# The division by the softmax sum done by ScalarE, one tile behind the exp, in a Perceiver layer

### Which function is being tuned?

```python
q = (x @ Wq).reshape(b, n, HEADS, DIM_HEAD).transpose(0, 2, 1, 3)
k = (context @ Wk).reshape(b, m, HEADS, DIM_HEAD).transpose(0, 2, 1, 3)
v = (context @ Wv).reshape(b, m, HEADS, DIM_HEAD).transpose(0, 2, 1, 3)
scores = jnp.einsum('bhnd,bhmd->bhnm', q, k) * scale
attn = jax.nn.softmax(scores, axis=-1)
out = jnp.einsum('bhnm,bhmd->bhnd', attn, v)
```

### What does the change do?

ScalarE multiplies the probabilities by the reciprocal of their sum. VectorE still makes the reciprocal.

```diff
 # ScalarE
+            def normalise(b, par, j):
+                act.wait_ge(rinv_ok, b * NJ + (j + 1))
+                act.activation(prob[:, par, j, :], prob[:, par, j, :], ACT.Copy, scale=rinv[:, par, j:j + 1]
+                               ).then_inc(prob_ok, 1)
...
                         exps(b + 1, 1 - par, min(t - 4, 3))
                     if fold and FOLD_AT < t <= FOLD_AT + NG_Q:
                         split_qp(pair + 1, t - FOLD_AT - 1)
+                    if more_n and t in (5, 6, 7, 9):
+                        normalise(b + 1, 1 - par, min(t - 5, 3))
                     if more_t and t == 7:
                         split_t(b + 2, 0, True)
                         split_t(b + 2, 1, True)
...
             split_t(1, 1, True)
+            normalise(0, 0, 0)
+            normalise(0, 0, 1)
             exps(0, 0, 2)
             take_q(1, (1,))
             exps(0, 0, 3)
+            normalise(0, 0, 2)
+            normalise(0, 0, 3)
 # VectorE
-            def normalise(b, par, j):
+            def invert(b, par, j):
                 dve.wait_ge(exp_ok, b * NJ + (j + 1))
                 dve.reciprocal(rinv[:, par, j:j + 1], rsum[:, par, j:j + 1]).then_inc(rinv_ok, 1)
-                dve.wait_ge(rinv_ok, b * NJ + (j + 1))
-                dve.tensor_scalar(prob[:, par, j, :], prob[:, par, j, :], rinv[:, par, j:j + 1], None,
-                                  ALU.mult).then_inc(prob_ok, 1)
...
-                            normalise(b + 1, 1 - par, min(t - 5, 3))
+                            invert(b + 1, 1 - par, min(t - 5, 3))
```

More of the change, by code:

```diff
@@ L890, in _ @@
                 if n in (NS - 3, NS - 2):
-                    normalise(0, 0, n - (NS - 3))
-            normalise(0, 0, 2)
-            normalise(0, 0, 3)
+                    invert(0, 0, n - (NS - 3))
+            invert(0, 0, 2)
+            invert(0, 0, 3)
             dve.wait_ge(q_out, 2 * NJ)
```

### What does the profiler show before the change?

How to read it: one execution, slowest core, us unless ns; L and a number is a source line. 1 busy time by engine, 2 the same in 40 slices (tenths; PEclk the granted TensorE clock), 3 DMA queues, 4 the chain that set the end, 5 groups by cost and what they waited for, 6 DMA issues and landing times.

```text
span 933.5 us, 14251 instructions
## 1 busy us (share of the span) xinstructions
PE 860.1 (92%) x4846; PEld 743.1 (80%) x4850; DVE 610.9 (65%) x1447; ACT 452.2 (48%) x668; POOL 299.6 (32%) x182
## 2 busy tenths in 40 slices
PE   5889999999999999999999999999999998788864
PEld 2869888988998899889888989898989876655652
DVE  6457665766476648565856584658564677789774
ACT  3434553545354536363635363635453554446633
POOL 3532325232523352435233432433342341101100
PEclk9989999999999999999999999999999999799987
DMA  7131322222122222222222222312222320000000
GB/s 233 36 97 46 96 63 80 64 78 78 62 79 61 80 61 80 61 80 67 73 70 86 68 66 74 85 55 82 60 88 71 128 77 1 1 1 11 12 6 17
DMA packets 51229, 61.50 MB, mean 66 GB/s; under 512 B 2800, under 2 KB 50176, under 8 KB 51200
## 3 DMA queue, kind: packets, MB, share of 16 engines
q1 hardware_dynamic: 51200, 61.13, 21.6%
HBM read 60.07 MB, written 1.05 MB: 65 GB/s over the span
## 4 chain that ended last, share of the span: by engine, by line
PE 72%; issue 14%; DVE 9%; ACT 4%; POOL 0%; DMA 0%; DVEq 0%; POOLq 0%; ACTq 0%
PE bank L1184 30%; PE bank L1209 27%; PE bank L1195 8%; PE bank L1220 2%; DVE pt_lo L763 2%; ACT prob L536 1%; PE bank L1165 1%; DVE prob L757 1%; PE bank L1274 1%; DVE qp_lo L787 1%; DVE prob L743 1%; PE bank L1363 1%; ACT qp_hi L542 1%; DVE prob L1046 0%; DVE prob L927 0%
## 5 line engine op out<-in xcount | busy, mean ns | idle before, releaser
L553 ACT ACTIVATE pt_hi<-bank 128x512 fp32r<-128x512 f32 (+1 forms) x208 | 124.4, 598 | 355.3 <-PE bank L1195 355.3
L743 DVE TENSOR_SCALAR_CACHE_REDUCE prob<-bank 128x402 f32<-128x402 f32 (+1 forms) x256 | 146.0, 575 | 143.7 <-PE bank L1184 143.3
L414 POOL TENSOR_TENSOR cn_lo<-raw_n,cn_hi 128x1024 fp32r<-128x1024 f32 x64 | 132.2, 2066 | 271.4 <-ACT cn_hi L532 271.4
L763 DVE TENSOR_TENSOR pt_lo<-bank,pt_hi 128x512 fp32r<-128x512 f32 (+1 forms) x208 | 143.0, 688 | 114.7 <-ACT pt_hi L553 114.6
L1209 PE MATMUL bank<-pt_hi,cn_hi 128*128 128x512 f32 (+1 forms) x416 | 183.1, 440 | 18.1 <-DVE pt_lo L763 17.9
L407 POOL TENSOR_TENSOR ct_lo<-raw_t,ct_hi 128x804 fp32r<-128x804 f32 x64 | 113.1, 1779 | 176.3 <-ACT ct_hi L524 175.8
L1209 PE MATMUL bank<-pt_lo,cn_hi 128*128 128x512 f32 (+1 forms) x416 | 164.8, 396 | 0.0
L1209 PE MATMUL bank<-pt_hi,cn_lo 128*128 128x512 f32 (+1 forms) x416 | 164.2, 395 | 0.0
L1184 PE MATMUL bank<-ct_hi,qp_hi 128*128 128x402 f32 (+1 forms) x512 | 135.9, 347 | 1.6 <-DVE qp_lo L787 1.6
L1184 PE MATMUL bank<-ct_lo,qp_hi 128*128 128x402 f32 (+1 forms) x512 | 135.7, 346 | 0.0
L1184 PE MATMUL bank<-ct_hi,qp_lo 128*128 128x402 f32 (+1 forms) x512 | 135.4, 345 | 0.0
(11 more groups left out here) (164 smaller groups left out, 963.8 us busy)
## 6 DMA issues: line engine op xcount, KB each, us to landing
raw_n<-in_ctx_nat SPq DMA_DIRECT2D x48, 512.0 KB, 3.8
raw_t<-in_ctx_t SPq DMA_DIRECT2D x48, 402.0 KB, 3.2
raw_t<-in_ctx_t SPq DMA_DIRECT2D x16, 395.0 KB, 3.6
raw_n<-in_ctx_nat SPq DMA_DIRECT2D x16, 65.0 KB
xs<-in_x SPq DMA_DIRECT2D x2, 512.0 KB, 4.1
prob<-in_w_gate SPq DMA_DIRECT2D x1, 1024.0 KB, 6.0
prob<-in_w_up SPq DMA_DIRECT2D x1, 1024.0 KB, 8.1
prob<-in_w_down SPq DMA_DIRECT2D x1, 1024.0 KB, 11.0
```

What stands on the lines that cost most here:

```text
L414: pool.tensor_tensor(cn_lo[0:n, lo:hi, :], raw_n[0:n, g % 2, 0:hi - lo, :], cn_hi[0:n, lo:hi, :].bitcast(F32), ALU.subtract).then_inc(n_lo ...
L553: act.activation(pt_hi[0:n, s, :], turn_ps[s][0:n, :], ACT.Copy).then_inc(pt_hi_ok, 1)
L743: dve.tensor_scalar(prob[:, par, j, lo:hi], score_ps[n % 2][:, 0:hi - lo], SCALE, None, ALU.mult, ALU.max, accum_out=cmax[:, par, j, c:c + ...
L763: dve.tensor_tensor(pt_lo[0:n, s, :], turn_ps[s][0:n, :], pt_hi[0:n, s, :].bitcast(F32), ALU.subtract).then_inc(pt_lo_ok, 1)
```

### What were the times without the change?

| | before |
|---|---|
| time, median of 3 runs | 935.67 us (931.47 to 937.02) |
| span of the profiled execution | 933.5 us |
| TensorE busy | 860.1 us (92%) |
| VectorE busy | 610.9 us (65%) |
| ScalarE busy | 452.2 us (48%) |
| GpSimd busy | 299.6 us (32%) |
| exp, L536, 64 times | 104.1 us, 1627 ns each |
| multiply by the reciprocal, L757, VectorE, 64 times | 91.2 us, 1426 ns each |
| pt_hi, L553, ScalarE, 208 times | 124.4 us, 598 ns each |
| pt_lo, L763, VectorE, 208 times | 143.0 us, 688 ns each |

### What did the forecast say?

TensorE was taken to bound the batches; ScalarE's fixed order would delay it 5.4 us a batch (folding about 5.3), 80 us over fifteen, plus perhaps 2 in the prologue: 935.7 + 82 = 1017; predicted 1016 us, range 985 to 1045.

### What happened to the run time?

The edit cost 7.5% of the run time.

The kernel became slower: 1004.0 us (median of 4 runs, 1001.55 to 1005.96) against 935.76 us (4 runs, 931.47 to 937.02). The ratio is 1.0745, with a 95% interval of 1.0715 to 1.0774, or 68 us. The profiled execution's span is 1004.2 us.

A forecast was written before the change was run, and what follows sets the result against it.

The forecast's parts named there:

- What bounds the stretch, and the most there was to win: From 60 to 750 us TensorE bounds; its 16.8 us of pt_lo waits cap the gain, under 2%.
- The price of a pass: Each of 64 ScalarE multiplies over 128x1601 costs 1.6 us, estimated from the same tile's exp, 1.63 us.
- The mechanism: On ScalarE, reciprocal wait, multiply and two splits make tile 9 3.0 us late; another multiply and split precede tile 11.
- The plain batch: In the batch ending near 513 us, tile 11 is ready about 515.5 against 510.07: 5.4 us lost a batch.
- The folding batch: Batches that also fold the queries lose about 5.3 us each.

### Why was the prediction right, and which of its terms were off?

The prediction forecast 1016 us, in a range of 985 to 1045 (its sum, 935.7 + 82, is 1017.7, written as 1017); 1004.0 us were measured. The main cause of the 68 us is where the multiplies of row tiles 2 and 3 stand in ScalarE's order: ahead of the high halves (pt_hi) of column tiles 9 and 11, which TensorE needs next. The multiply of tile 2 moreover waits for its reciprocal with two context splits queued behind it. With those two row tiles alone on ScalarE the kernel took 994.8 us, with tiles 0 and 1 alone 939.0 us, and with all four on ScalarE but the multiplies of tiles 2 and 3 moved one or two steps later 941.5 us, against 935.3 us before the change.

- **What bounds the stretch, and the most there was to win.** The prediction said that TensorE bounds the batches and waits 16.8 us in all for the low half of the probabilities, so that a lighter VectorE could give back under 2%. The runs fit: with every multiply off VectorE and the late ones moved behind the critical splits, the kernel was no faster than before but 0.6% slower, and TensorE still waited 15.5 us from 60 to 750 us. A kernel with no multiply on either engine was not tried, so the ceiling itself is not measured. The prediction also spread the 16.8 us evenly, as 1.1 us a batch. In the trace it was 0.65 or 0.66 us ahead of tile 9 in plain batches, 1.68 to 1.70 us ahead of tile 11 in folding ones, and 0.35 us in one other.
- **The price of a pass.** 1.6 us was taken from the exp over the same tile, and 1.63 us was measured. The Trainium skill, in "ScalarE: Activation LUTs" (What ACT_TABLE_LOAD costs), gives a tile with one pointer operand about 280 ns and 0.833 ns per column, from which 1601 columns would take an estimated 1.61 us; the trace agrees, with 1.63 us.
- **The mechanism.** A wait, a multiply and two splits ahead of tile 9, then a multiply and a split ahead of tile 11. The trace after the change shows just this: the bank of tile 9 was ready at 446.39 us, its high half began at 450.03 us, and TensorE stood still for 3.16 us where it had been 0.66 us. That is 2.5 us more, where 3.0 us had been forecast. The Trainium skill says in "PSUM — Partial Sum Buffer" (Engine vs sequencer instructions) that ScalarE's queue is strictly first in, first out; the trace agrees, with 3.6 us from the ready bank to its high half.
- **The plain batch.** 5.4 us was forecast. In the batch traced above it was 5.28 us at tile 11, and the plain batches of the loop became 4.7 to 5.4 us longer, 5.0 us in the mean. The 5.4 us rest in part on a misread row: 510.07 us is the start of a merged piece, and the first product of tile 11 began at 509.83 us, with which the same sum gives 5.7 us.
- **The folding batch: the term that was mis-sized.** The prediction put "about 5.3 us" on it without a sum of its own; it was 4.1 us (53.32 against 49.20 us). Before the change TensorE already stood still for 1.70 us ahead of tile 11 in these batches, since VectorE's multiply of row tile 3 took 3.21 us ahead of the low half of that tile. That wait went with the multiply, so part of the new delay fell on time that was lost before. How much was not measured alone. With seven folding batches in the kernel the term is an estimated 8 of the 12 us by which 1016 lay above 1004, and the plain batches are some 3 more.
- **The clock, which the prediction did not name.** Behind the new stalls TensorE ran stretches at 1.2 GHz: the granted clock was 0.96 from 60 to 750 us, where it had been 1.00, and its busy time rose by 35 us. Added to the rise in its waits for the low half (16.8 to 46.4 us), that seems to account for the whole loss, but the 35 us are mostly no cost. Where 11 spare products in the stall kept the clock at 1.00, folding batches stayed at 53.3 us and plain ones at 47.07 us, where 46.99 to 47.62 us were seen after the change. In the traced batch the low half of tile 11 was ready at 457.31 us and its products began at 457.87 us behind the slow ones, so the clock cost it at most about 0.56 us. The last two batch intervals lost more: 50.54 and 24.71 us at clocks of 0.95 and 0.97, against 48.84 and 23.65 us at 1.00 with the spare products. From these batch lengths the clock's share of the 68 us is estimated at some 4 us. The last but one interval grew by 5.2 us (from 45.33 us), close to the forecast loss of a batch, but 1.7 us of that were the clock's: luck, not foresight.

### What carries over to other kernels?

When work moves to an engine with idle time, do not look at its busy share. Look at the instruction that will stand right behind the new one, whom that feeds, and what the new one waits for: here ScalarE was 48% busy, and the same 64 passes cost 68 us in one order and 6 us in another. An increase in busy time at a lower clock, or a longer sum of waits on another engine, is not a cost until the batch is seen to be longer for it. With ScalarE's multiply cut to 2 of 1601 columns, which leaves most of the division out, ScalarE waited longer for reciprocals (118.6 against 89.0 us), and the kernel was 54 us faster. Filling TensorE's stall with spare products, which kept the clock up there, made the kernel 11 us slower: in most folding batches the clock fell behind a later wait instead.

### What did the runs show of the hardware that was not expected?

TensorE's clock fell from 2.4 to 1.2 GHz behind waits of about 3 us, in some batches for about 6 us (granted 0.50 from 451.3 to 457.5 us), and the products of one tile then started 0.43 us apart in place of 0.23. With spare products in that stall it fell in some batches behind a wait of 1.8 us. It did not fall on every such wait: with only row tiles 2 and 3 on ScalarE, where the longest wait was 3.1 us, it stayed at 1.00 from 60 to 750 us.

A multiply of the same 128x1601 tile took ScalarE 1.61 to 1.64 us each time, but VectorE 1.05 to 3.21 us. In the trace before the change the long ones go with GpSimd's splits. All 23 multiplies over 1.3 us started while such a split was running, and none of the 41 that took 1.05 or 1.06 us did. In a folding batch the split of 2.38 us started 0.02 us ahead of the multiply of row tile 3, which took 3.21 us. In a plain batch that multiply started 0.2 us ahead of the split and took 1.05 us, and the split took 3.10 us. So the one that started second was the longer for it, but no run took GpSimd's splits away, and the cause is not shown.
